# Sheaf pass of a four-layer graph network: VectorE operations of 512 and 1024 columns issued in pieces of 256

### What does this kernel compute?

```python
xi, xj = xf[col], xf[row]                    # rows of 64 (4 x 16) of both ends of each edge
Fve = _householder(_mlp(cat([xi, xj])))      # one orthogonal 4 x 4 matrix an edge
Fue = _householder(_mlp(cat([xj, xi])))
msg = einsum('eka,ekb,ebh->eah', Fve, Fue, xj.reshape(-1, 4, 16))
msg = msg * (dis[col] * dis[row])[:, None, None]
agg = segment_sum(msg.reshape(-1, 64), col, num_segments=n)
lap = elu(agg)
out = (1 + tanh(epsilons)) * xr - lap
```

### What does the change do?

Each multiplication of 512 columns in `behind` becomes two of 256 (four steps each), each addition of 1024 columns four of 256, each message addition of 512 columns two of 256 (only the second reports), and the addition into `pair` two of 256. The pieces of one operation follow each other without a wait between them; order, buffers and results are the same. The additions into `acc`, which have one operand in PSUM, are left whole.

```diff
--- before.py
+++ after.py
@@ -59,7 +59,7 @@
 EPS = 1e-5
 HID = 16
 NPAR = 6
-SHEAF_LINKS = 31 + 2 * 5
+SHEAF_LINKS = 32 + 2 * 12
 TROW = C + 2 * HID
 SPLIT = 3
 
@@ -1720,22 +1720,30 @@
                         if b == 0:
 
                             dve.wait_ge(*upto(message_ready, 2 * BR + 2 * s + h, i, 2))
-                        xb = bc(x[:, :, b * H:(b + 1) * H], 2, D)
-                        m = both[s % 2][:, b::D, h * HB:(h + 1) * HB].rearrange("p a u -> p u a")
                         part = (low_parts if b < 2 else high_parts)[:, b % 2, :]
-                        nc.vector.tensor_tensor(part.rearrange("p (u a h) -> p u a h", a=D, h=H), xb,
-                                                bc(m, 3, H), ALU.mult).then_inc(*link.next())
+                        for q in range(2):
+                            these = slice(q * GROUP, (q + 1) * GROUP)
+                            m = both[s % 2][:, b::D, h * HB + q * GROUP:h * HB + (q + 1) * GROUP].rearrange("p a u -> p u a")
+                            nc.vector.tensor_tensor(part.rearrange("p (u a h) -> p u a h", a=D, h=H)[:, these, :, :],
+                                                    bc(x[:, these, b * H:(b + 1) * H], 2, D), bc(m, 3, H),
+                                                    ALU.mult).then_inc(*link.next())
                         multiplied = link.n
                         yield
                     dve.wait_ge(*link.upto(multiplied))
-                    nc.vector.tensor_tensor(low_parts, low_parts, high_parts, ALU.add).then_inc(*link.next())
+                    for q in range(4):
+                        now = low_parts[:, q // 2, q % 2 * GROUP * C:(q % 2 + 1) * GROUP * C]
+                        nc.vector.tensor_tensor(now, now, high_parts[:, q // 2, q % 2 * GROUP * C:(q % 2 + 1) * GROUP * C],
+                                                ALU.add).then_inc(*link.next())
                     halved = link.n
                     yield
                     dve.wait_ge(*link.upto(halved))
                     if h == 0:
                         dve.wait_ge(*upto(used, 2 * s, i, 2))
-                    nc.vector.tensor_tensor(messages[s % 2][:, h * HB * C:(h + 1) * HB * C], low_parts[:, 0, :], low_parts[:, 1, :],
-                                            ALU.add).then_inc(message_ready.sem, 1)
+                    for q in range(2):
+                        part = slice(q * GROUP * C, (q + 1) * GROUP * C)
+                        ins = nc.vector.tensor_tensor(messages[s % 2][:, h * HB * C:(h + 1) * HB * C][:, part],
+                                                      low_parts[:, 0, part], low_parts[:, 1, part], ALU.add)
+                    ins.then_inc(message_ready.sem, 1)
                     yield
                 for h in range(2):
                     add(s - 1, h, i)
@@ -1811,7 +1819,8 @@
                 now = link.n
                 fill()
                 dve.wait_ge(*link.upto(now))
-                tensor(pair, low_outer, high_outer, ALU.add)
+                for r in range(2):
+                    tensor(pair[:, r, :], low_outer[:, r, :], high_outer[:, r, :], ALU.add)
                 now = link.n
                 dve.wait_ge(*upto(rooted, s + 1, i))
                 nc.vector.reciprocal(roots[:, :, :], roots[:, :, :]).then_inc(*link.next())
```

### What does the profiler show before the change?

How to read it: one execution, slowest core, us unless ns; L and a number is a source line. 1 busy time by engine, 2 the same in 40 slices (tenths; PEclk the granted TensorE clock), 3 DMA queues, 4 the chain that set the end, 5 groups by cost and what they waited for, 6 DMA issues and landing times. The chain is left out here.

```text
span 17811.8 us, 225411 instructions
## 1 busy us (share of the span) xinstructions
PE 9484.5 (53%) x45163; PEld 8182.5 (46%) x45164; DVE 7687.4 (43%) x31680; ACT 2411.4 (14%) x5584; POOL 12012.2 (67%) x12407
## 2 busy tenths in 40 slices
PE   2333334333358888854444533333533335788886
PEld 1333333333357777644444433333433334676765
DVE  6333334333333333246666333333233332677777
ACT  0000000000012222210000100000100001555554
POOL 1777775777757777427777477777477772677774
PEclk9555556555557778655555555555555555555555
DMA  2111123111122222201111211112111112222223
GB/s 76 38 26 26 26 25 81 26 26 26 26 31 39 39 40 39 22 20 26 26 26 26 22 26 26 26 26 25 23 26 26 26 26 15 63 60 60 60 60 42
DMA packets 614843, 614.66 MB, mean 35 GB/s; under 512 B 314031, under 2 KB 374612, under 8 KB 614518
## 3 DMA queue, kind: packets, MB, share of 16 engines
q0 software_dynamic: 396752, 438.90, 15.4%
q1 hardware_dynamic: 217766, 171.81, 3.3%
HBM read 531.95 MB, written 77.83 MB: 34 GB/s over the span
## 5 line engine op out<-in xcount | busy, mean ns | idle before, releaser
L550 POOL DMA_INDIRECT gin_rows<-node_table,gin_index_now x5280 | 5017.6, 950 | 2461.1 <-issue 1603.1
L675 PE MATMUL gin_ps<-gin_rows,gin_onehot 128*128 128x64 f32 x10560 | 2593.5, 427 | 3966.7 <-DMA gin_rows<-node_table,gin_index_now 3966.7
L675 PEld LDWEIGHTS gin_ps<-gin_rows,gin_onehot 128*128 128x128 f32 x10560 | 2350.1, 327 | 4227.0 <-DMA gin_rows<-node_table,gin_index_now 3688.7
L550 POOL DMA_INDIRECT rel_rows<-relation_table,rel_index_now x3520 | 3343.0, 950 | 1327.8 <-issue 1067.2
L675 PE MATMUL rel_ps<-rel_rows,rel_onehot 128*128 128x64 f32 x7040 | 1726.0, 427 | 2756.2 <-DMA rel_rows<-relation_table,rel_index_now 2756.2
L675 PEld LDWEIGHTS rel_ps<-rel_rows,rel_onehot 128*128 128x128 f32 x7040 | 1567.0, 328 | 2915.3 <-DMA rel_rows<-relation_table,rel_index_now 2179.3
L601 DVE TENSOR_TENSOR acc<-acc,gin_ps 128x64 f32 x5280 | 1147.2, 217 | 3842.8 <-PE gin_ps L675 3842.6
L1514 POOL DMA_INDIRECT sheaf_rows<-sheaf_table,sheaf_index_now x1760 | 1914.6, 1088 | 541.3 <-issue 518.7
L550 POOL DMA_INDIRECT msgp_rows<-message_table,msgp_index_now x1764 | 1667.9, 946 | 704.0 <-issue 518.9
L601 DVE TENSOR_TENSOR acc<-acc,rel_ps 128x64 f32 x3520 | 763.0, 217 | 2962.8 <-PE rel_ps L675 2962.5
L612 DVE TENSOR_SCALAR gin_onehot<-iota,gin_drel_now,gin_weight_now 128x128 f32<-128x128 f32 x5280 | 1854.6, 364 | 0.2 <-issue 0.2
(11 more groups left out here) (327 smaller groups left out, 13921.8 us busy)
## 6 DMA issues: line engine op xcount, KB each, us to landing
gin_rows<-node_table,gin_index_now POOLq DMA_INDIRECT x5280
rel_rows<-relation_table,rel_index_now POOLq DMA_INDIRECT x3520
sheaf_places<-places SPq DMA_DIRECT2D x110, 512.0 KB
relation_table<-rel_table SPq DMA_DIRECT2D x52, 1024.0 KB, 4.2
msgp_features<-in_features SPq DMA_DIRECT2D x1764, 16.0 KB
msgp_rows<-message_table,msgp_index_now POOLq DMA_INDIRECT x1764
sheaf_rows<-sheaf_table,sheaf_index_now POOLq DMA_INDIRECT x1760
node_table<-mlp_staged SPq DMA_DIRECT2D x52, 128.0 KB, 2.0
```

Source lines behind the costliest of these rows:

```text
L550: nc.gpsimd.indirect_dma_start(out=rows[:, slot * width:(slot + 1) * width], out_offset=None, in_=table, in_offset=bass.IndirectOffsetOnAx ...
L675: ins = nc.tensor.matmul(ps[j % RING][:, u * C:(u + 1) * C], onehot[:, slot, :], rows[:, slot * C:(slot + 1) * C], start=True, stop=True)
```

### How fast was the old version?

| what | value |
|---|---|
| median of 3 runs | 17821.11 us |
| the profiled execution | 17813.63 us, span 17811.8 us |
| TensorE, VectorE, ScalarE, GpSimd busy, of the span | 53%, 43%, 14%, 67% |
| busy in the stretch 15400 to 16400 us (sheaf pass): TensorE, VectorE, ScalarE, GpSimd | 833.54, 788.04, 591.35, 781.91 us of 1000 |
| GpSimd instructions in that stretch and in the next 1000 us | 716, 717 |
| granted TensorE clock in that stretch | 0.50 |
| VectorE's wait for ScalarE's `root` (L1817 <- L1576), stretch 15400 to 17500 us | 409.5 us in 94 waits |
| TensorE's wait for gathered rows (L1626), same stretch | 11.7 us in 13 waits |

### What did the forecast say?

GpSimd was taken to bound the sheaf pass at 22.35 us a batch, until the loop of TensorE and ScalarE limits it at 21.8 us. The gain, 0.5 us times 110 batches, is 55 us: 17768 us, range 17715 to 17828 us.

### What happened to the run time?

Slower: a run takes 3.6% more time than it did.

The changed kernel takes 18450.84 us (median of 4 runs, 18441.32 to 18476.15) beside 17822.82 us of the kernel before on the same chip: ratio 1.0357, interval 1.0343 to 1.0371. That is 628 us slower, where 55 us faster was forecast.

What follows compares the result with a forecast made beforehand.

Steps and rivals of the forecast that it cites:

- GpSimd sets the pace of the pass: Sheaf pass: GpSimd never rests, taking 22.35 us a batch of 16 gathers, with a constant 0.30 us idle before each.
- short pieces take away most of the ordinary delays: Sheaf pass gathers: pieces of 256 columns cap one delay near 0.3 us, cutting excess from 2.4 to 1.2-1.5 us a batch.
- The step that failed: Sheaf pass: a gather waits only for VectorE's running two-operand SBUF operation; whole excess 2.4 us a batch.
- The case against faster that I named: Sheaf pass: back-to-back pieces block GpSimd until the last ends, adding 27 us: 17848 us; slower by over 0.2%, chance 0.09.
- The cost to VectorE: Sheaf pass: pieces cost VectorE some 1.2 us more a batch, hidden in its 4.4 us wait for ScalarE.
- The bound on the gain: Sheaf pass: the loop between TensorE and ScalarE allows 21.8 us a batch, limiting the gain to 0.5 us a batch.

### Why was the prediction wrong?

The change issued VectorE's two-operand operations of 512 and 1024 columns in the sheaf pass in pieces of 256. The main cause of the loss: with the multiplications in pieces, about one of a batch's 16 gathers (GpSimd's indirect DMAs of the edges' rows) misses its turn and is shut out until VectorE is next idle. The gathers' busy time grew from 1914.6 to 2551.5 us, by 636.9 us, and the kernel by 628 us. In 2000 us of the pass 71 gathers of over 1.9 us, most of them 8 to 10 us, carried 558.7 of the 594.5 us by which gathers exceeded 0.94 us; before, the whole excess was 216.3 us.

- The prediction said that GpSimd sets the pace of the pass, and that was right. It idles a constant 0.30 us before each gather in both kernels, and the loss is in its own instructions.
- It said that short pieces take away most of the ordinary delays, down to 1.2 to 1.5 us of excess a batch, and that was right. All gathers but the 71 had 35.8 us of excess in 2000 us, where 216.3 us had been; with the pieces kept and the long gathers gone (the run with eight waits below) the excess was 107.8 us in 2000 us, 1.1 us a batch.
- The step that failed: "a gather waits for the end of the two-operand SBUF operation that runs at its start, and gets in before the next". I read it off two held-up gathers and took it for every gather. It holds for most. But in the changed kernel one gather let 29 operations pass and took 9.87 us. The trace before had such a gather too, outside the rows that the step was read from. It took 4.85 us, let nine operations pass and got in at 15906.61 + 4.85 - 0.82 = 15910.64, at VectorE's next gap (rows below; the 0.82 us from getting in to the end are an estimate from a gather of 1.50 us, 16042.36 to 16043.18). The case against faster that I named, pieces that keep GpSimd out until the last of them has ended, had the right kind of event. Its size was wrong: I ended the block with the pieces of one operation (27 us in all), and it ends with the whole unbroken stretch of VectorE's work.
- What ends a long gather is shown by two runs. With a wait of VectorE for its own result after each multiplication (eight a batch), which leaves it idle for about 0.1 us, and all pieces kept, the kernel took 17667.67 us, against 18450.84 us without the waits and 17809.43 us for the kernel before beside it; no gather took over 1.64 us. With one such wait a batch, placed ahead of the old idle moment, the gathers of 9.87 us shrank to 6.31 us and the kernel took 17991.46 us. Neither run takes a piece away, so neither the number of pieces nor VectorE's time is the cause.
- Which pieces matter: with the multiplications alone in pieces the kernel took 18415.79 us, with the additions alone in pieces 17821.18 us, beside 17809.43 us for the kernel before.
- The cost to VectorE, forecast at 1.2 us a batch, was (7804.2 - 7687.4) / 110 = 1.1 us of busy time a batch, and it was hidden, as forecast: its wait for ScalarE's `root` did not shrink but grew, from 4.4 to 9.2 us a batch, since the rows came late.
- The bound on the gain was mis-sized as well. I let the loop of TensorE and ScalarE allow 21.8 us a batch, from one turn of 21.53 us. In the trace after it turned once in 20.26 us, and with the eight waits a batch the pass ran at 21.1 us a batch with GpSimd still the one that never waited. The turn of 21.53 us was no limit. So the pieces together with the waits, which leave no gather shut out, gained 142 us, where 55 us had been forecast for the pieces.

The long gather of the kernel before, and the gap of 0.03 us (15910.64 to 15910.67) at which it got in:

```profile
15906.61 4.85 POOL L1514 DMA_INDIRECT sheaf_rows<-sheaf_table,sheaf_index_now  x1 [0.30 <-DVE typ L1737]
...
15910.36 0.28 DVE L1749 TENSOR_TENSOR dst_side<-row_i 128x128 f32<-128x128 f32 x1
15910.67 0.23 DVE L1806 TENSOR_TENSOR dst_side<-dst_side 128x64 f32<-128x64 f32 x1
```

On the ordinary delays the Trainium skill's page "SBUF — State Buffer", section "Who interferes with whom", says that a VectorE instruction with two SBUF inputs contends with a GpSimd instruction that reads SBUF. The same page of the Trainium skill, section "Summary: rules for kernel authors", says that the second of the two to issue is blocked until the first finishes. The gather of 1.50 us of the kernel before, held by an addition of 1024 columns, agrees. The gather of 9.87 us does not: it waited for 29 instructions, not for the first, and here the measurement decides.

What makes a gather miss its turn, and what lets some that missed it in soon after, is open. Of the 71, 48 asked within 0.025 us of the start of a VectorE operation of 256 columns (starts within a pair taken 0.335 us apart), but 38 others that did so were not shut out, and in the kernel before only 1 of 112 that asked within 0.025 us of the start of an operation of 512 columns was. Moving the border between the two pieces (3 and 5 steps: 18251.01 us; 5 and 3 steps: 18435.21 us) left 66 and 72 long gathers in 2000 us, so the one alignment in time that was put to the test does not explain them. Nor does every miss end in a shut-out: of 53 gathers of the changed kernel that asked within 0.02 us of the start of one and the same pair of pieces, 37 took 9.86 to 9.88 us and 16 only 1.61 or 1.62 us, getting in right behind the pair though VectorE was not idle there. With the multiplications alone in pieces, 37 of 103 long gathers ended so, after 2.24 us. That short operations are involved is only suggested: with the multiplications whole, 31 gathers that asked within a pair of operations of 64 columns were shut out.

### What carries over to other kernels?

Where GpSimd issues indirect DMAs beside a dense stream of two-operand VectorE operations, look at the longest gathers and not at their mean, and look for VectorE's idle moments: here they were what bounded a shut-out. Cutting operations shorter helped here only together with such rests; the rests without the pieces were not measured. VectorE had slack, a wait for its own last result after each multiplication put its next operation off by about 0.2 us, and eight of them a batch turned a loss of 628 us into a gain of 142 us. And a rule read off two rows should be put to the maximum of its group over the whole pass before a sum is built on it.

### What did the runs show that I had not expected?

- Waiting made the kernel faster: with eight added waits a batch the changed kernel took 17667.67 us, 0.8% below the kernel before.
- VectorE showed no sign of the contention. In the stretch of the 9.87 us gather its pairs of pieces took 0.75 us, as elsewhere.
- An idle time of 0.03 us, from 16080.36 to 16080.39, was enough to let a gather in, and so it was for 70 of the 71 long gathers (0.03 or 0.04 us).
- With the multiplications left whole, their operations of 512 columns did not free a gather once it was shut out: one took 4.93 us with four of them passing.
